# Scan stage of a state-space and expert kernel: a new placement of the woven work, and a later store of the B and C rows

**Profile.** The page is one execution under the profiler, slowest core; times in us unless marked ns, Lnnn a source line. Parts: engine busy times, 40 slices in busy tenths (PEclk is TensorE's granted clock), DMA queues, the critical chain, the costliest instruction groups (busy, mean ns, idle before and its releaser), DMA issues. The chain is left out here.

```text
span 2732.3 us, 37219 instructions
## 1 busy us (share of the span) xinstructions
PE 2523.3 (92%) x9666; PEld 1449.9 (53%) x9666; DVE 2283.0 (84%) x3736; ACT 1837.2 (67%) x3659; POOL 2287.0 (84%) x2129
## 2 busy tenths in 40 slices
PE   7899999999999999999999999999999988799996
PEld 3445555555555454555455555555555544588864
DVE  3898989898989898989898989989898989655555
ACT  5576767777686867676768686767777674355537
POOL 2889898989898989989998989898989898576654
PEclk8999999999999999999999999999999999899999
DMA  3333343434334333343433333343434334487666
GB/s 89 94 109 113 108 128 103 132 98 128 106 120 117 115 108 111 110 128 113 118 116 112 118 116 111 109 128 102 132 102 128 102 122 135 150 237 226 201 202 223
DMA packets 249004, 349.64 MB, mean 128 GB/s; under 512 B 75863, under 2 KB 123611, under 8 KB 248412
## 3 DMA queue, kind: packets, MB, share of 16 engines
q1 hardware_dynamic: 230892, 294.08, 36.6%
q0 software_dynamic: 15600, 44.79, 4.6%
q10 hardware_dynamic: 2304, 8.39, 0.8%
HBM read 288.72 MB, written 58.45 MB: 127 GB/s over the span
## 5 line engine op out<-in xcount | busy, mean ns | idle before, releaser
L685 POOL TENSOR_TENSOR hc<-h,c_rep 128x512 f32<-128x512 f32 x832 | 1048.8, 1272 | 101.9 <-DMA c_rep<-bc_rows 52.7
L1040 PE MATMUL y_ps<-hc,dg_inv 128*128 128x512 f32 x1664 | 856.4, 606 | 16.4 <-POOL hc L685 15.7
L668 POOL TENSOR_TENSOR h<-x_conv,b_rep 128x512 f32<-128x512 f32 x640 | 804.6, 1271 | 34.5 <-PE y_ps L1040 13.1
L1233 DVE TENSOR_TENSOR_SCAN h<-a_ps,carry,h 128x512 f32<-128x512 f32 x640 | 808.7, 1272 | 9.7 <-ACT score L836 5.4
L778 ACT ACTIVATE a_ps<-dt,a_mat 128x512 f32<-128x512 f32 x640 | 438.6, 687 | 410.9 <-DVE h L1233 407.4
L1062 PEld LDWEIGHTS g_ps<-b_steps,x_conv_rows 128*128 128x128 f32 x3072 | 406.8, 195 | 233.0 <-issue 202.0
L1217 DVE SCALAR_TENSOR_TENSOR h<-a_ps,h 128x512 f32<-128x512 f32 x640 | 429.6, 671 | 94.0 <-ACT a_ps L778 93.9
L1040 PEld LDWEIGHTS y_ps<-hc,dg_inv 128*128 128x128 f32 x1664 | 286.9, 191 | 303.4 <-issue 224.9
L1062 PE MATMUL g_ps<-b_steps,x_conv_rows 128*128 128x128 f32 x3072 | 416.4, 279 | 31.5 <-ACT x_conv_rows L861 15.9
L778 ACT ACTIVATE h<-dt,a_mat 128x512 f32<-128x512 f32 x384 | 268.8, 712 | 62.0 <-POOL hc L685 61.6
L1241 DVE TENSOR_TENSOR_SCAN h<-g_ps,carry,h 128x512 f32<-128x512 f32 x192 | 245.4, 1278 | 24.2 <-ACT h L778 20.8
(11 more groups left out here) (268 smaller groups left out, 3514.8 us busy)
## 6 DMA issues: line engine op xcount, KB each, us to landing
c_rep<-bc_rows SPq DMA_DIRECT2D x512, 256.0 KB, 3.5
b_rep<-bc_rows SPq DMA_DIRECT2D x320, 256.0 KB, 3.8
gathered<-slot_rows SPq DMA_DIRECT2D x144, 129.5 KB
gathered<-y_planes SPq DMA_DIRECT2D x32, 512.0 KB, 6.7
x_t<-in_x_t SPq DMA_DIRECT2D x16, 512.0 KB, 4.5
x_tok<-in_x_tok SPq DMA_DIRECT2D x16, 512.0 KB, 4.1
out<-x_t ACTq DMA_DIRECT2D x16, 512.0 KB, 3.3
x_t_rows<-y_gated SPq DMA_DIRECT2D x15, 512.0 KB, 2.6
```

The costliest lines, as they stand in the source:

```text
L668: nc.gpsimd.tensor_tensor(h[:, i % SLOTS, e], x_conv[:, u[1] % 2, chunk(i, e)], b_rep[:, n % BS], ALU.mult).then_inc(u_ready, 1)
L685: nc.gpsimd.tensor_tensor(hc[:, i % HCS, e], h[:, i % SLOTS, e], c_rep[:, i % CS], ALU.mult).then_inc(hc_pool, 1)
L1040: nc.tensor.matmul(y_ps[:, e], by, hc[:, i % HCS, e], start=first_one, stop=(i % HALF == HALF - 1)).then_inc(summed, 1)
L1233: nc.vector.tensor_tensor_scan(slot, a_ps[:, e], slot, before_it, ALU.mult, ALU.add).then_inc(scanned, 1)
```

**Starting point.**

| | before |
|---|---|
| time, median of three | 2735.37 us |
| profiled execution: its own time, its span | 2734.41 us, 2732.3 us |
| PE busy (share of span) | 2523.3 us (92%) |
| VectorE (DVE) busy | 2283.0 us (84%) |
| GpSimd (POOL) busy | 2287.0 us (84%) |
| ScalarE (ACT) busy | 1837.2 us (67%) |
| first and last start of a plain scan (L1233) | 64.4 us, 2344.5 us |

**Reference program.**

```python
xz = x @ in_proj_w.T + in_proj_b
x_in, z = jnp.split(xz, 2, axis=-1)
x_conv = silu(causal_conv4(x_in, conv_w) + conv_b)            # 512 channels
x_dbl = x_conv @ x_proj_w.T
dt_low, Bm, Cm = x_dbl[..., :64], x_dbl[..., 64:80], x_dbl[..., 80:]
dt = softplus(dt_low @ dt_proj_w.T + dt_proj_b)
def step(h, inp):                                              # 16 states per channel
    A_bar = jnp.exp(dtt[..., None] * A)
    B_bar = (A_bar - 1.0) / safe_A * Bt[:, None, :]
    h = A_bar * h + B_bar * xt[..., None]
    y = jnp.einsum('bds,bs->bd', h, Ct) + D * xt
y = ys * silu(z)
x1 = layernorm(x + y @ out_proj_w.T + out_proj_b)
# then: router (top 2 of 16 experts), expert and shared MLPs, residual, layernorm
```

**Patch.** Only constants change: the items at which tiles, the B products (U_AT), the decays (A_AT), the input differences (DU_AT), the scatters and other woven steps are placed move by one to four items, some further; the B and C rows are stored at pair 22 instead of 18, and their parts loaded at pair 25 instead of 21.

```diff
-        PLACE = [("x1", 0), ("x0", 1), ("c0", 3), ("c1", 5), ("d3", 8), ("T2", 9), ("T3", 10), ("d2", 12), ("o0", 16), ("o1",
-                 17), ("x2", 22), ("r0", 26), ("x3", 26), ("r1", 27), ("c2", 31), ("c3", 32), ("t1", 35), ("t0", 36), ("r2", 36),
-                 ("low", 37), ("r3", 38), ("bc", 41), ("lg", 44), ("d1", 48), ("d0", 48), ("z1", 49), ("z3", 50), ("pf", 54),
-                 ("z0", 55), ("T1", 55), ("z2", 57), ("T0", 62)]
-        U_AT = [-2, -1, None, 1, None, 6, 7, None, 8, None, 15, 18, 19, None, 25, None, 28, 31, None, 32, None, 37, 39, None, 41,
-                None, 46, 49, 51, None, 55, None]
-        A_AT = [-2, 1, 3, 3, 5, 6, 9, 12, 13, 15, 17, 18, 23, 23, 24, 29, 30, 33, 32, 37, 37, 38, 43, 43, 46, 46, 49, 52, 55, 54,
+        PLACE = [("x1", 1), ("d3", 2), ("x0", 3), ("c1", 5), ("c0", 6), ("T3", 9), ("T2", 11), ("d2", 13), ("o0", 17), ("o1",
+                 17), ("x2", 22), ("r0", 26), ("r1", 27), ("x3", 27), ("c2", 31), ("c3", 31), ("t1", 35), ("t0", 36), ("r2", 37),
+                 ("low", 38), ("r3", 41), ("bc", 41), ("lg", 42), ("d0", 47), ("d1", 48), ("z1", 49), ("z3", 51), ("z0", 52),
+                 ("pf", 53), ("z2", 54), ("T1", 56), ("T0", 62)]
+        U_AT = [-3, 0, None, 1, None, 6, 8, None, 12, None, 15, 17, 20, None, 26, None, 28, 30, None, 31, None, 37, 38, None, 40,
+                None, 47, 51, 53, None, 57, None]
+        A_AT = [-3, 0, 2, 3, 4, 6, 9, 11, 11, 13, 14, 18, 23, 24, 25, 28, 30, 31, 33, 37, 37, 38, 43, 44, 45, 45, 49, 52, 55, 55,
                 57, 57]
-        DU_AT = [None, None, 2, None, 5, None, None, 10, None, 14, None, None, None, 25, None, 29, None, None, 34, None, 37,
+        DU_AT = [None, None, 2, None, 5, None, None, 10, None, 14, None, None, None, 25, None, 29, None, None, 34, None, 38,
                  None, None, 44, None, 48, None, None, None, 56, None, 60]
-        SCATTER_AT = (1, 3, 5, 6, 8, 12, 14, 15)
-        ADD_RELU_AT = (56, 58, 24, 26)
+        SCATTER_AT = (2, 3, 4, 6, 8, 10, 13, 16)
+        ADD_RELU_AT = (57, 58, 24, 28)
         Z_AT = (50, 16)
-        STEPS_AT = (46, 48, 56, 57, 62, 63)
+        STEPS_AT = (46, 47, 55, 57, 62, 63)
         SUMS_AT = (22, 24)
-        SILU_AT = (10, 38)
-        SQUARES_AT = ((51, 54, 55), (16, 20, 21))
+        SILU_AT = (11, 38)
+        SQUARES_AT = ((50, 53, 55), (17, 20, 21))
         LOGS_AT = ((54, 55), (22, 23))
-        TURN_AT, ENDS_AT, BOTH_AT = 50, 52, 48
-        MAX_AT, INDEX_AT, IDS_AT, CHOOSE_AT, CANDIDATES_AT, REDUCE_AT, PLACES_AT, NOTED_AT = 48, 49, 50, 51, 55, 56, 59, 62
-        ROOT_AT, INVERSE_AT, NORMALISE_AT = 25, 27, 35
-        GATE_AT, HALO_IN_AT, HALO_OUT_AT = 59, 0, 53
-        SKIP_AT = (25, 29, 38, 40)
-        TOKENS_AT, ROWS_OUT_AT, BC_OUT_AT, PARTS_AT = 8, 18, 18, 21
+        TURN_AT, ENDS_AT, BOTH_AT = 54, 57, 52
+        MAX_AT, INDEX_AT, IDS_AT, CHOOSE_AT, CANDIDATES_AT, REDUCE_AT, PLACES_AT, NOTED_AT = 48, 49, 51, 51, 56, 57, 60, 62
+        ROOT_AT, INVERSE_AT, NORMALISE_AT = 28, 31, 33
+        GATE_AT, HALO_IN_AT, HALO_OUT_AT = 60, 3, 56
+        SKIP_AT = (25, 28, 38, 42)
+        TOKENS_AT, ROWS_OUT_AT, BC_OUT_AT, PARTS_AT = 9, 18, 22, 25
```

**Forecast.** No engine is full; TensorE's 134 us busy in a 142 us unit leave at most 8 us. Waits of 2.9 + 1.4 + 1.0 give 5.3 us, 3 counted for each of 15 units: 45 us, 2690 us, between 2650 and 2738 us.

**Effect.** Run time stayed within half a per cent, down by 0.36%.

| | before | after |
|---|---|---|
| time, median of 16 runs each | 2733.86 us (2731.39 to 2740.39) | 2725.13 us (2715.16 to 2734.71) |
| ratio, 95% interval | | 0.9964 (0.9949 to 0.9978) |
| profiled execution: its own time, its span | 2734.41, 2732.3 us | 2731.83, 2729.6 us |
| PE, DVE, POOL busy | 2523.3, 2283.0, 2287.0 us | 2551.7, 2315.4, 2286.9 us |

The kernel became 0.36% faster, about 9 us, not 45. Its runs now spread over 20 us where they spread over 9. The profiled execution is one of the longer ones of the changed kernel; in it the scan stage is as long as before. Of the 16 executions the eight between 2715 and 2722 us had a mean granted clock of TensorE of 0.971 to 0.978 of 2.4 GHz, the eight between 2728 and 2735 us one of 0.969 to 0.971. TensorE and VectorE are busy for 28 and 32 us more, with the same 9666 and 3736 instructions: some of these became longer.

What follows compares the result with a forecast made beforehand.

Steps and rivals of the forecast that it cites:

- The kernel gets faster: Whole kernel: faster by over 0.3% with chance 0.80, within 0.3% with 0.08, slower by over 0.3% with 0.12.
- the forecast of 45 us: Whole kernel: 3 us won in each of 15 units, 45 us, giving 2690 us.
- The decay of pair 10: Scan stage: VectorE's 2.87 us wait for this decay, made by ScalarE ahead of item 16's sigmoid and square; 2.9 us counted.
- the factor of pair 7: Pair 7's first scan waits 1.36 us; GpSimd's product of pair 3 now precedes two B products; 1.4 us counted.
- The store at pair 22: B and C rows are ready when stored, so GpSimd's 3.6 us wait per unit should go; 1.0 us counted.
- TensorE's 134 us leave at most 8 us per unit: Scan stage: TensorE is busy 134.17 us in a unit of 142 us, which limits the gain to 8 us.
- 3 of 5.3 us are kept: Per unit: three waits sum to 5.3 us; VectorE's remaining waits for TensorE's differences meet some, so 3 us count.
- The strongest way to the other side: Earlier decays (pairs 8, 9, 10) hold ScalarE, PSUM banks free later, TensorE falls behind: 1.5 us net loss per unit, 2758 us.

**Why the prediction was wrong on the size.**

**What decided the time.** The change made the rest of each unit (items 48 to 63 and 0 to 22) 3.0 us shorter, 85.4 to 82.4 us, and the middle (items 22 to 48), where TensorE is busy 98 to 99% of the time, longer by 3.1 us on average, 57.8 to 60.9 us. The sum is nearly zero in the profiled execution; the medians differ by 9 us, 0.6 us per unit where 3 were counted. The middle's 3.1 us have three parts. The first is the main cause, as without it a unit is 1.5 us shorter than before (141.6 against 143.1 us):

- Falls of the granted clock to 1.2 GHz at items 43 to 45, in 10 of 14 units: 1.7 us or, three times, 3.3 us each, about 1.7 us per unit. With the tile of the router's logits (small matmuls of 16 columns) alone moved from item 42 to 44 they were gone, and the kernel took 2712.1 us instead of 2725.1; that is 0.9 us per unit, as four units then had a fall at item 26, worth 1.0 us.
- One small sum of VectorE that took 2.2 us instead of 0.35: 0.66 us per unit. With it taken out the kernel took 2716.4 us; with both edits 2705.7 us.
- 0.6 to 0.9 us left: without the sum and without a fall the middle is 58.59 us, and 58.34 with the tile moved as well, against 57.73 before, and TensorE is busy for 58.50 and 58.26 us of it against 56.52. It has 7 and 5 more matmul records there, among them the last three of the output projection placed at item 17. This is read as work that is behind at item 22 and is paid for in the stretch that has no room; it was argued from the traces and not tested by a run of its own.

The prediction, point by point:

- *The kernel gets faster.* Right, by 0.36% (ratio 0.9964, 0.9949 to 0.9978). The range, 2650 to 2738 us, held the time, but the forecast of 45 us was five times what came.
- *The decay of pair 10, made at item 14 instead of 17, comes in time, and the factor of pair 7 comes 1.4 us earlier.* Right in kind: VectorE's waits for decays fell from 67.9 to 27.8 us in 1800 us, and the 13 waits for the factor from 1.4 to 0.6 us each. Against the 40 us stand 28.6 us of new waits for GpSimd's B products, as the same instruction (L1217) now waits for its other operand.
- *The store at pair 22 ends GpSimd's wait of 3.6 us for the C copy; 1 us of it counts.* The wait went, but no gain from it is shown: with the store and the load of the parts put back to pairs 18 and 21 GpSimd waited 1.2 us per unit, the unit lengths were the same, and the kernel took 2732.2 us (ratio 0.9981, 0.9966 to 0.9997), within the spread of the changed one. The wait stood in the middle, where TensorE was idle for 1.2 us in all before the change. What the 3.6 us cost there stays open.
- *"TensorE's 134 us leave at most 8 us per unit", and 3 of 5.3 us are kept.* **This is the step that failed.** The 3 us kept came out as 0.6 us per unit. The 8 us are a sum over the unit. By stretch, TensorE had 1.2 us of idle time in the 57.7 us of the middle and 6.9 us in the 85.4 us of the rest. The 3 us that were counted did come, in the rest; that what gets TensorE behind, or makes it slower, lengthens the middle was not in the sum.
- *The strongest way to the other side: decays placed earlier hold ScalarE up and TensorE falls behind.* ScalarE did wait longer for scans before a decay (335.7 us in 1800, before 306.2), but TensorE was idle for only 0.5 us of a middle, so it did not wait for ScalarE there: what made the middle longer was the clock, a VectorE instruction and TensorE's own load.

**The small sum.** GpSimd runs its products one behind the other, and L1295, VectorE's sum of 128x4 values, reads two operands from SBUF. It took 0.35 us where it ended as one product ended and the next began, and otherwise lasted until GpSimd's whole chain ran dry: 2.2 us in the changed kernel, up to 4.6 us with only the moves of items 0 to 22 made. A fill in the same place took 0.06 us. The Trainium skill, "SBUF — State Buffer", section "Who interferes with whom", says that a VectorE instruction with two SBUF inputs contends with a GpSimd instruction that reads SBUF, over a port pair that is locked exclusively, and that the order of issue decides who blocks. The traces agree that VectorE is blocked; but three products that started 0.85 to 3.3 us after the sum of 4.56 us went ahead of it, so here the order of issue did not decide. The same section lets `tensor_scalar` take the shared ports when it runs in a two-port mode; that agrees with the run in which the sum had a single SBUF operand and still took 2.21 us. In the kernel before the sum took 0.35 us all 15 times, so a reader of its page had no row for the stand, only two operands in SBUF and 84% of GpSimd busy.

**The clock.** In the changed kernel the granted clock went to 0.50 of 2.4 GHz while the two stretches of 3 us before it show TensorE busy for 3.00 us each; the fall shown of the kernel before comes with a stretch in which it was busy for 1.10 of 3.00 us. In the changed kernel a fall costs nothing in the rest (82.37 us with a clock of 0.98, 82.38 us with 1.00) and 1.7 or 3.3 us in the middle. That holds for its place in the rest, not for every one: with only the moves of items 0 to 22 made, a rest with a fall 39 us behind its start took 83.84 us, and one with a fall 14 us behind it 82.23 us. The Trainium skill, "TensorE: Matmul & The Clock Gate", section "What's actually happening", says that activity is what releases the throttle; the fall behind idle time agrees with it, while for those in the middle, whose busy time is modelled, the rows show no idle time before them. In the middle they come while tiles of small matmuls are run (32x32, 16 columns), and moving one such tile by two items took them away there; what in that stretch brings them on is left open.

**What to carry to other kernels.**

Divide a pipelined unit by stretches before you count what a new order can win: idle time of the fullest engine in one stretch does not help in another, and a wait in a stretch where that engine has almost none may be worth nothing (here 1.2 us of GpSimd's for a C copy, whose return left the unit lengths as they were). When an order changes, list the instructions whose duration can change, not only their waits: those of VectorE that share ports with GpSimd, and TensorE's at a fall of the clock. Here the small sum was better given to ScalarE, as a bias of the activation that follows (2705.7 us against 2712.1 us with the logits tile at item 44).

**What was not expected of the hardware.**

- A VectorE sum of 128x4 values takes 0.35, 2.2 or 4.56 us by when it starts against a chain of GpSimd products of 1.27 us each; it was passed over by three of them in the longest case. With one SBUF operand (`tensor_scalar`) it took 2.21 us as well.
- A fall of the granted clock to 1.2 GHz cost 1.7 or 3.3 us in one stretch of a unit and nothing in another, and its place moved when one small tile was moved by two items. The runs of the changed kernel lie between 2715 and 2735 us, the eight faster ones with a mean granted clock of 0.971 to 0.978 and the eight slower ones with 0.969 to 0.971; the four without the small sum and with the tile at item 44 lie between 2705.5 and 2706.5 us. That the number of falls in the middle differs from run to run would fit this, but only one execution of each kernel has a trace.
